# Loads and stores counted on one semaphore for each group of an image, and three buffers for the halves of f

**Trace summary.** The page is one execution under the profiler, slowest core; times in us unless marked ns, Lnnn a source line. Parts: engine busy times, 40 slices in busy tenths (PEclk is TensorE's granted clock), DMA queues, the critical chain, the costliest instruction groups (busy, mean ns, idle before and its releaser), DMA issues.

```text
span 1873.0 us, 57218 instructions
## 1 busy us (share of the span) xinstructions
PE 1748.1 (93%) x19630; PEld 1566.8 (84%) x19630; DVE 1374.6 (73%) x2392; ACT 1267.4 (68%) x2179; POOL 1425.3 (76%) x1325
## 2 busy tenths in 40 slices
PE   1899999999999999999999999999999999999997
PEld 1788888888888988888988888988888888888986
DVE  8577777777777777777777777777777777777754
ACT  1676666776676776676766666777677777667773
POOL 4677787887777877777877787777778777778783
PEclk9999999999999999999999999999999999999999
DMA  7699999999999999999999999999999999999976
GB/s 244 154 268 274 279 284 298 281 283 278 278 288 296 278 286 274 281 285 296 282 278 279 278 293 284 278 280 288 275 301 283 290 279 289 289 294 275 286 196 186
DMA packets 646003, 514.49 MB, mean 275 GB/s; under 512 B 416224, under 2 KB 645856, under 8 KB 645984
## 3 DMA queue, kind: packets, MB, share of 16 engines
q1 hardware_dynamic: 645984, 514.25, 93.8%
HBM read 205.92 MB, written 205.52 MB: 220 GB/s over the span
## 4 chain that ended last, share of the span: by engine, by line
DMA 42%; PE 29%; SPq 8%; issue 6%; POOL 6%; DVE 5%; ACT 2%; DVEq 0%; ACTq 0%; POOLq 0%
DMA x_ring<-in_x_dram 41%; SPq L309 4%; PE f_bank L781 3%; PE f_bank L782 3%; PE y_banks L781 3%; PE f_bank L783 3%; POOL fp L380 3%; PE y_banks L782 3%; PE y_banks L783 3%; POOL x_lo L373 3%; DVE stats L590 2%; PE even_bank L836 2%; PE even_bank L838 2%; PE even_bank L837 2%; SPq L296 2%
## 5 line engine op out<-in xcount | busy, mean ns | idle before, releaser
L373 POOL TENSOR_TENSOR x_lo<-x_ring,x_hi 128x448 fp32r<-128x448 f32 x896 | 926.9, 1068 | 257.3 <-ACT x_hi L485 257.0
L590 DVE BATCH_NORM_STATS2 stats<-x_ring 128x6 f32 (+1 forms) x896 | 512.4, 615 | 290.6 <-DMA x_ring<-in_x_dram 289.3
L718 DVE SCALAR_TENSOR_TENSOR x_ring<-y_banks,bfuse,x_ring 128x896 f32 (+3 forms) x512 | 516.2, 1018 | 103.5 <-PE y_banks L783 103.0
L380 POOL TENSOR_TENSOR fp<-f_pair,fp 128x896 f16<-128x896 f32 x224 | 424.9, 1897 | 109.6 <-ACT fp L506 109.1
L485 ACT ACTIVATE x_hi<-x_ring 128x448 fp32r (+1 forms) x896 | 444.4, 568 | 0.0
L836 PE MATMUL even_bank<-band_hi,ft 128*128 128x96 f16 (+3 forms) x3136 | 411.5, 203 | 6.1 <-DMA ft<-fp 6.1
L837 PE MATMUL even_bank<-band_lo,ft 128*128 128x96 f16 (+3 forms) x3136 | 410.0, 203 | 0.0
L838 PE MATMUL even_bank<-band_hi,ft 128*128 128x96 f16 (+3 forms) x3136 | 408.3, 202 | 0.0
L836 PEld LDWEIGHTS even_bank<-band_hi,ft 128*128 128x128 f16 x3136 | 298.3, 99 | 94.0 <-issue 85.5
L781 PE MATMUL f_bank<-x_hi,wn_hi 128*128 128x448 f32 (+1 forms) x896 | 356.9, 398 | 5.7 <-POOL wn_lo L399 4.4
L509 ACT ACTIVATE o_hi<-even_bank,o_scale 128x448 fp32r<-128x448 f32 x224 | 142.1, 635 | 314.6 <-PE even_bank L838 313.9
(11 more groups left out here) (107 smaller groups left out, 2567.7 us busy)
## 6 DMA issues: line engine op xcount, KB each, us to landing
x_ring<-in_x_dram SPq DMA_DIRECT2D x224, 896.0 KB, 6.4
out_dram<-x_ring SPq DMA_DIRECT2D x224, 896.0 KB, 4.7
ft<-fp SPq DMA_TRANSPOSE x224, 4.3
wconv_raw<-in_L_conv_W_conv_dram SPq DMA_DIRECT2D x1, 256.0 KB
wfuse_raw<-in_L_conv_W_fuse_dram SPq DMA_DIRECT2D x1, 128.0 KB
bfuse<-in_L_conv_b_fuse_dram SPq DMA_DIRECT2D x2, 0.5 KB
taps_row<-in_L_conv_wck_dram SPq DMA_DIRECT2D x2, 0.0 KB
taps_row<-in_L_conv_bck_dram SPq DMA_DIRECT2D x2, 0.0 KB
```

The costliest lines, as they stand in the source:

```text
L373: pool.tensor_tensor(x_lo[:, s, t, 0:CHUNK], x_ring[:, t, bass.ds(at, CHUNK)], x_hi[:, s, t, 0:CHUNK].bitcast(F32), ALU.subtract).then_inc ...
L380: pool.tensor_tensor(fp[:, 1, :], f_all, fp[:, 0, :], ALU.subtract).then_inc(fl_ready, 1)
L590: ins = nc.vector.bn_stats(stats[:, t, bass.ds(BN * k, BN)], x_ring[:, t, bass.ds(at, CHUNK)])
L718: ins = nc.vector.scalar_tensor_tensor(xs, y_halves[:, h, :, lo:hi], bfuse[:, h:h + 1], xs, ALU.add, ALU.add)
```

**Old kernel.**

| what | value |
|---|---|
| time, median of 3 runs | 1870.41 us (1869.85 to 1870.62) |
| profiled execution | 1874.72 us, span 1873.0 us |
| TensorE matmul busy | 1748.1 us, 93% |
| VectorE, ScalarE, GpSimd busy | 1374.6, 1267.4, 1425.3 us |
| mean granted TensorE clock | 0.98 |
| DMA | 514.49 MB, mean 275 GB/s; the hardware queue's packets 93.8% of 16 engines' span |
| load, store, transpose of a group, issue to landing | 6.4, 4.7, 4.3 us (224 of each) |

**Computes.**

```python
def reference(x, ...):
    def conv(x, W_conv, b_conv, wk, bk, wck, bck, wk2, bk2, wck2, bck2, W_fuse, b_fuse):
        f = relu(einsum('nchw,oc->nohw', x, W_conv) + b_conv)
        g = relu(x.mean((2, 3)) @ W_conv.T + b_conv)
        kern1 = ((g[:, :, None] * wk + bk) * wck + bck).reshape(N, CM, 5, 5)
        kern2 = ((g[:, :, None] * wk2 + bk2) * wck2 + bck2).reshape(N, CM, 3, 3)
        o1 = _dw_conv(f, kern1, dil=1, pad=2)
        o2 = _dw_conv(f, kern2, dil=2, pad=2)
        y1 = einsum('nchw,oc->nohw', o1, W_fuse) + b_fuse
        y2 = einsum('nchw,oc->nohw', o2, W_fuse) + b_fuse
        return concatenate([y1, y2], axis=1)
    return x + conv(group_norm(x, groups=32), ...)
```

**Change tried.**

- Loads and stores: `x_loaded` and `y_stored` become seven semaphores each, one for each group of an image. A store waits only for VectorE's sum. A load waits for the store before it, on that group's semaphore. The waits of each store for the store and the load before it are gone, and so are the waits between the loads of the start.
- `fp` has three buffers, taken as those of `ft` are; ScalarE and GpSimd no longer wait for the transpose of the group before. `t_done` becomes three semaphores, one for each buffer; TensorE waits on the count of its buffer.
- `wconv_raw` and `wsq` share the space of `ft` and `wn`, which are used only later.

```diff
-        fp = sb("fp", [P, 2, TILES * 2 * TILE], F16)
+        fp = sb("fp", [P, 3, 2, TILES * 2 * TILE], F16)
...
-        wconv_raw = sb("wconv_raw", [P, C])
+        wconv_raw = ft[:, 2, :, :].rearrange("p a m -> p (a m)")[:, 0:2 * C].bitcast(F32)
...
-        wsq = sb("wsq", [P, C])
+        wsq = wn[:, :, :].rearrange("p t o -> p (t o)")
...
-        x_loaded = sem("x_loaded")
-        y_stored = sem("y_stored")
+        x_loaded = [sem(f"x_loaded{k}") for k in range(GROUPS)]
+        y_stored = [sem(f"y_stored{k}") for k in range(GROUPS)]
...
-        t_done = sem("t_done")
+        t_done = [sem(f"t_done{k}") for k in range(3)]
...
+        def turned(n, j):
+            return 16 * (n + 1) if j == GROUPS - 1 else 16 * (GROUPS // 2 * n + j // 2 + 1)
...
-        def loaded(n, j):
-            return 16 * (group_no(n, j) - GROUPS + 1)
+        def loads_of(n):
+            return 16 * n
+        def stores_of(n):
+            return 16 * (n + 1)
...
-                load(1, k - GROUPS, x_loaded)
-                sp.wait_ge(x_loaded, loaded(1, k - GROUPS))
-            START = 16 * (AHEAD - GROUPS)
-            sp.sem_inc(y_stored, START)
+                load(1, k - GROUPS, x_loaded[k - GROUPS])
...
                 sp.dma_start_transpose(ft[:, sl, :, :].rearrange("p a (q c) -> p (a q) c", c=CM),
-                                       fp[:, :, :].rearrange("p a m -> p (a m)")).then_inc(t_done, 16)
-            def store(k, loads=True, earlier=True):
+                                       fp[:, sl, :, :].rearrange("p a m -> p (a m)")).then_inc(t_done[sl], 16)
+            def store(n, j):
+                k = group_no(n, j)
                 sp.wait_ge(y_added, Y_START + y_no(k + 1, 1))
                 sp.sem_inc(sp_paced, 1)
-                if earlier:
-                    sp.wait_ge(y_stored, 16 * k + START)
+                sp.dma_start(out_chunks[k // GROUPS, :, :, bass.ds(k % GROUPS * CHUNK, CHUNK)],
+                             x_ring[:, :, bass.ds((k % RING) * CHUNK, CHUNK)]).then_inc(y_stored[j], 16)
+            def load_ahead(n, j):
+                k = group_no(n, j)
+                m = k + AHEAD
+                if not isinstance(k, int) or k > 0:
+                    sp.wait_ge(y_stored[j - 1], stores_of(n if j > 0 else n - 1))
                     sp.sem_inc(sp_paced, 1)
-                    sp.wait_ge(x_loaded, 16 * k + START if loads else START + 16 * (CHUNKS - AHEAD))
-                    sp.sem_inc(sp_paced, 1)
-                sp.dma_start(out_chunks[k // GROUPS, :, :, bass.ds(k % GROUPS * CHUNK, CHUNK)],
-                             x_ring[:, :, bass.ds((k % RING) * CHUNK, CHUNK)]).then_inc(y_stored, 16)
-            def load_ahead(k):
-                m = k + AHEAD
                 sp.dma_start(x_ring[:, :, bass.ds((m % RING) * CHUNK, CHUNK)],
-                             x_chunks[m // GROUPS, :, :, bass.ds(m % GROUPS * CHUNK, CHUNK)]).then_inc(x_loaded, 16)
+                             x_chunks[m // GROUPS, :, :, bass.ds(m % GROUPS * CHUNK, CHUNK)])\
+                    .then_inc(x_loaded[(j + AHEAD) % GROUPS], 16)
             def step(n, j, plain):
                 g = group_no(n, j)
                 if plain or g + CONV_LEAD < CHUNKS:
                     transpose(g + CONV_LEAD, j + CONV_LEAD)
                 if plain or g > 0:
-                    loads = plain or g - 1 < CHUNKS - AHEAD
-                    store(g - 1, loads, plain or g > 1)
-                    if loads:
-                        load_ahead(g - 1)
+                    before = (n, j - 1) if j > 0 else (n - 1, GROUPS - 1)
+                    store(*before)
+                    if plain or g - 1 < CHUNKS - AHEAD:
+                        load_ahead(*before)
...
-            store(CHUNKS - 1, loads=False)
-            sp.wait_ge(y_stored, START + 16 * CHUNKS)
+            store(N - 1, GROUPS - 1)
+            for j in range(GROUPS):
+                sp.wait_ge(y_stored[j], stores_of(N - 1))
...
-            def rest_of_f(g):
+            def rest_of_f(g, j):
+                s = small_slot(j)
                 pool.wait_ge(fh_ready, g + 1)
-                if not isinstance(g, int) or g > 0:
-                    pool.wait_ge(t_done, 16 * g)
-                pool.tensor_tensor(fp[:, 1, :], f_all, fp[:, 0, :], ALU.subtract).then_inc(fl_ready, 1)
+                pool.tensor_tensor(fp[:, s, 1, :], f_all, fp[:, s, 0, :], ALU.subtract).then_inc(fl_ready, 1)
...
-            def round_f(g):
+            def round_f(g, j):
                 act.wait_ge(gf_ready, g + 1)
-                if not isinstance(g, int) or g > 0:
-                    act.wait_ge(t_done, 16 * g)
-                nc.scalar.activation(fp[:, 0, :], f_all, ACT.Copy).then_inc(fh_ready, 1)
+                nc.scalar.activation(fp[:, small_slot(j), 0, :], f_all, ACT.Copy).then_inc(fh_ready, 1)
...
-                        act.wait_ge(x_loaded, loaded(n + 1, j + ROUND_LEAD - GROUPS))
+                        act.wait_ge(x_loaded[j + ROUND_LEAD - GROUPS], loads_of(n + 1))
...
-                    dve.wait_ge(x_loaded, loaded(image_ahead, k))
+                    dve.wait_ge(x_loaded[k], loads_of(image_ahead))
...
-                pe.wait_ge(t_done, 16 * (g + 1))
+                pe.wait_ge(t_done[small_slot(j)], turned(n, j))
```

**Effect.** Run time went down by 3.0%.

The changed kernel takes 1812.54 us (1808.72 to 1820.51) against 1870.13 us: ratio 0.9701, 95% interval 0.9667 to 0.9736, that is 3.0% faster. The profiled execution took 1808.72 us, with a span of 1806.9 us and a mean granted TensorE clock of 0.995, where it was 0.98.

The account below looks back on a forecast made before the run. TensorE was taken to bound the steady steps, with transfers beside it nearly full. 31 us less stall at the group averages and a few us of clock were to bring 1870.13 us to 1838 us, range 1800 to 1868.

Parts of the forecast that it names:

- TensorE waits at the group average, which waits for the last group's load; that wait and the clock behind it are what can be won.: At each image's group average: about 2.1 us of stall and 1.7 us of clock loss, 118 us in all.
- up to 3.8 us an image: Stall and clock loss together at the group average of each of 31 images, 118 us in all.
- Each of two removed waits brings the load forward, 0.6 us by the buffers of f and 0.5 us by the store.: Ahead of the last group's load: without ScalarE's and the store's waits, it can be issued about 1.1 us earlier.
- Only gaps of 0.2 us a step are filled, 1 us an image.: Five steps from the queue's empty stretch to the last group's load: 1 us less stall an image, 31 us.
- the forecast had five: Five steps between the DMA queue's empty stretch and the last group's load, each filling a gap of about 0.2 us.
- the 1.1 us that it was cut down from: How much earlier the last group's load can be issued with both waits gone, about 0.6 and 0.5 us a group.
- And a few of clock.: Behind the group average: a few us of TensorE clock loss saved, besides the 31 us of stall.
- 1.7 us an image of clock loss: After the group average the granted clock is 0.64, then 0.51, in two 2 us stretches, losing about 1.7 us.
- The other side: the store shares the engines with the load.: The statistics' load lands about 0.3 us later in each image; kernel about 1880 us; chance of slower 0.08.

**Why the prediction was right in direction and range, and short by almost half.**

The main cause: the store no longer waits for the load before it. With the semaphores of loads and stores alone, and f's halves still in one buffer, the kernel took 1809.92 us (ratio 0.9659 to the kernel before); with that one wait put back into it, 1862.40 us (0.9935), which is some four fifths of the gain. Without the wait the load of an image's last group comes earlier, so its statistics and TensorE's group average do, and TensorE waits less for them. The two measured parts of the gain are 41.6 us less wait for the average and 21.7 us less matmul time by the clock, of 66.1 us of span.

- *TensorE waits at the group average, which waits for the last group's load; that wait and the clock behind it are what can be won.* Right. Making the average late by two statistics in the changed kernel, with everything else left alone, brought back 46.8 us of span; its rows have 32.9 us more wait and 16.9 us more lost by the clock. Only "up to 3.8 us an image" was too much: the clock fell behind 17 of 30 averages and not behind all.
- *Each of two removed waits brings the load forward, 0.6 us by the buffers of f and 0.5 us by the store.* This step failed for the buffers. The three buffers alone made the kernel 2.0% slower (1908.54 us), and beside the semaphores they bring nothing (0.9701 with both, 0.9659 without the buffers, the intervals overlap). The store, held by the earlier load, waited behind the transpose in any case: issuing the transpose sooner only left it beside the load that the store was waiting for. The last two loads ahead of the average then took 6.8 us to land in place of 6.5, loads started further apart, and TensorE waited 0.55 us longer for the average of an image. With ScalarE's wait for the transpose back, and the three buffers kept, the kernel took 1882.68 us, ratio 1.003. Taking a wait away is worth something only if what comes next in the same queue isn't held by another.
- *Only gaps of 0.2 us a step are filled, 1 us an image.* Too small. The store's wait closes a loop through the load itself: 6.5 us to landing, 0.45 us to the store's issue, 0.8 us to the next load's: 7.7 us a step. TensorE's own steps, from one group's first convolution to the next group's and without the two behind the average, take 7.0 to 7.65 us, 7.5 on average, so the loads fell behind it. Without the wait the loads follow the transposes, which come 7.0 to 7.6 us apart, 7.3 on average in the steps ahead of the average, and the loads catch up on TensorE. From the first load behind the queue's empty stretch to that of the image's last group there are four steps (the forecast had five); they took 30.9 us before and 29.2 us after, 1.7 us less, of which 1.35 us show as a shorter wait at the average. The price of that wait was read from its own length (118.5 us, 0.5 us a group), but its cost is the difference between the loop and the step that the loads keep without it, added up from the empty stretch on. That this 1 us lies near the 1.35 us measured is in part luck: over half of the 1.1 us that it was cut down from was the buffers' share, which gave nothing.
- *And a few of clock.* The term that was most out. The forecast named 1.7 us an image of clock loss, and then let nearly all of it stand. 17 stretches at 1.2 GHz, 58.0 us together, went altogether, so 29 us of clock; 21.7 us show as a fall of TensorE's busy time, and why not all isn't known. It isn't proportional to the wait: leaving out the first image, the clock fell after 17 of 30 waits of some 2.1 us (the kernel before), after 11 of 30 of mostly 1.8 us (the average made late by two statistics), and after none of 0.7 us (the changed kernel).
- *The other side: the store shares the engines with the load.* It did not come to that. Stores now issued about when the load landed, or before, took longer themselves, 5.0 us in place of 4.7 at the median, and the loads landed in 6.3 us, not 6.4.

What is left of the average's wait, 0.7 us, is no longer the load's: it is the same 0.72 us in nearly every image, and two more statistics of 0.61 us lengthened it by 1.05 us. Before, the average came 4.5 us behind the landing of the last group's load in every image. After, it comes up to 4.9 us behind it, 4.7 us on average: in 22 of 31 images VectorE's sum, which stands between these statistics, waits up to 0.26 us for TensorE's own last convolution, which it never did before. From the end of that sum to the average it is 1.58 us of VectorE's work in each image, before and after. One such average, in VectorE's timeline (start and length in us):

```profile
902.73 1.68 DVE L595 BATCH_NORM_STATS2 stats<-x_ring 128x6 f32 x3 [0.63 <-DMA x_ring<-in_x_dram]
904.59 1.15 DVE L723 SCALAR_TENSOR_TENSOR x_ring<-y_banks,bfuse,x_ring 128x896 f32 x1 [0.18 <-PE y_banks L788]
905.66 0.62 DVE L595 BATCH_NORM_STATS2 stats<-x_ring 128x6 f32 x1
906.32 0.34 DVE L664 BATCH_NORM_AGGREGATE chan<-stats 128x2 f32<-128x42 f32 x1
```

Not settled: why the kernel with the wait put back is still 0.65% faster than the one before. The difference lies at the average too: 5.7 us less wait there and 5.9 us less by the clock, of 12.3 us of span. It lacks the waits between the loads of the start and the store's wait for the store before, which had cost the queue 2.2 us in all, it counts on seven semaphores, and its weights share the space of other buffers; its loads landed in 6.3 us at the median and not 6.4. None of these parts was run by itself. And that the load lands later with an earlier transpose beside it is seen in the rows; in which part of the transfer engines it loses the time isn't.

**What to carry to other kernels.**

In a queue that issues in order, look for waits that close a loop of their own through a transfer (issue, landing, wait, next issue), and compare the loop's length with the step of the bounding engine and with the pace of what feeds the queue: a few tenths of a microsecond over them add up until something resets them. Giving a waiting engine more buffers helps only if the queue behind it can use the earlier data; here it moved a transfer into the way of a more urgent one. And a wait of TensorE behind which its clock falls costs more than itself: shortening it from 2.1 to 0.8 us an image gave 42 us directly and some 22 to 29 us by the clock.

**What the runs showed of the hardware.**

- Waits of about 1.8 us, once in an image of some 56 us, were enough for TensorE's granted clock to fall to 1.2 GHz after 11 of 30 of them (the average made late by two statistics); 0.7 us never was. The length alone doesn't decide: of the waits of 1.76 to 1.77 us in that kernel 9 were followed by a fall and 18 weren't, and in the kernel before one of 1.71 us was and one of 2.29 us wasn't. Behind one such wait the clock stood at 0.50 from 316 to 318 us while the engine was fully busy.
- On one and the same queue, a transpose issued 0.8 to 1.1 us earlier behind a load (3.7 and 3.6 us behind its issue in the kernel before, 2.9 and 2.5 with the three buffers alone, in the two steps ahead of the average) went with a time to landing of that load of 6.8 us in place of 6.5; with ScalarE's wait for the transpose back, and the transpose at 3.6 us again, it was 6.5. The Trainium skill, page "DMA: Bandwidth & Descriptors", section "Queues, rings and completion order", says that descriptors are taken in ring order but that a later one's write may finish before an earlier one's. No run here shows that order among descriptors. What the runs show is that an earlier transfer isn't shielded from a later one: here, 0.3 us of 6.5.
